# Turns of expert tiles: loops on three engines written out

## The diff under test

The loops over the turns on TensorE, ScalarE and VectorE become loops of the program that writes the code, so every turn is straight code with constant semaphore counts and addresses. The instructions of a turn and their order on each engine stay. The loops on GpSimd and SyncE stay.

```diff
@@ TensorE
             turn(0)
             turn(1)
             second_list()
-            with pe.Fori(2, TURNS1) as n:
+            for n in range(2, TURNS1):
                 turn(n)
             pe.wait_ge(s_list, 2)
-            with pe.Fori(TURNS1, TURNS - 1) as n:
-                turn(n)
-            turn(TURNS - 1, True)
+            for n in range(TURNS1, TURNS):
+                turn(n, n == TURNS - 1)
@@ ScalarE
-            for s in range(SLOTS):
-                hidden(0, s)
-            with act.Fori(1, TURNS) as n:
+            for n in range(TURNS):
                 for s in range(SLOTS):
                     hidden(n, s)
@@ VectorE
             turn(0, beside=second)
             turn(1, beside=second)
             second_list_copy()
-            with dve.Fori(2, TURNS1 - 1) as n:
+            for n in range(2, TURNS1 - 1):
                 turn(n)
             dve.wait_ge(s_list, 2)
-            with dve.Fori(TURNS1 - 1, TURNS - 1) as n:
-                turn(n)
-            turn(TURNS - 1, True)
+            for n in range(TURNS1 - 1, TURNS):
+                turn(n, n == TURNS - 1)
             result(TURNS - 1, SLOTS - 1)
```

## The program it belongs to

```python
probs = softmax(t @ gate_W + gate_b)
idx, gw = argmax(probs), max(probs)
hid = gelu(einsum('nd,edf->enf', t, W1) + b1)        # 128 -> 512, tanh form
out_all = einsum('enf,efd->end', hid, W2) + b2       # 512 -> 128
out = einsum('ne,end->nd', one_hot(idx), out_all) * gw
h = h + out
```

## The kernel as it stood

| | |
|---|---|
| timed, median of 3 | 1282.33 us |
| span of the profiled execution | 1309.9 us |
| TensorE matmuls busy | 1269.3 us, 97% |
| VectorE / ScalarE / GpSimd busy | 998.3 / 796.0 / 408.7 us |
| DMA queue q8, instructions | 122 packets, 2.00 MB |
| DMA queue q14, instructions | 48 packets, 0.39 MB |
| first transpose of the expert stage | at 1088.6 us |
| TensorE busy in 1200 to 1220 us | 20.00 of 20 us, granted clock 1.00 |
| TensorE busy in 1100 to 1120 us | 13.83 of 20 us, granted clock 0.95 |
| TensorE busy in 1120 to 1140 us | 19.85 of 20 us, granted clock 0.88 |
| eight matmuls at 1120.85 and 1122.55 us | 1.92 and 1.91 us |

### Its profile

One profiled execution on the slowest core, in us unless ns is written; L12 is line 12 of the kernel. 1 busy time (PEld: TensorE's weight loads), 2 busy tenths in 40 slices (PEclk: granted clock), 3 DMA queues, 4 the chain that ended last, 5 costly groups with the idle time before them and its releaser, 6 DMA issues.

```text
span 1309.9 us, 43267 instructions
## 1 busy us (share of the span) xinstructions
PE 1269.3 (97%) x15924; PEld 943.5 (72%) x15925; DVE 998.3 (76%) x2445; ACT 796.0 (61%) x1787; POOL 408.7 (31%) x268
## 2 busy tenths in 40 slices
PE   8999999999999999999999999999999876899998
PEld 6567777666777777667677666667776556899998
DVE  3678788878888887777777888877777866677776
ACT  2466666666666666666666666666666663456555
POOL 0000222222222222222222222222222156466666
PEclk9999999999999999999999999999999998899999
DMA  9422333333333333333333333333330013343332
GB/s 389 174 77 78 91 90 91 91 91 91 90 91 91 91 91 91 91 91 90 91 90 91 91 90 91 91 90 91 91 90 16 14 20 92 107 116 103 103 102 65
DMA packets 95146, 124.80 MB, mean 95 GB/s; under 512 B 56619, under 2 KB 77149, under 8 KB 94592
## 3 DMA queue, kind: packets, MB, share of 16 engines
q1 hardware_dynamic: 38400, 102.47, 24.6%
q0 software_dynamic: 56576, 19.93, 7.3%
HBM read 101.27 MB, written 20.82 MB: 93 GB/s over the span
## 4 chain that ended last, share of the span: by engine, by line
PE 81%; DVE 7%; issue 5%; DVEq 3%; ACT 1%; POOL 1%; DMA 1%; another core or an unknown queue 1%; SPq 0%; POOLq 0%; ACTq 0%
PE bank_emb L478 21%; PE bank_s L549 9%; PE bank_x L563 7%; PE bank_y L458 6%; PE bank_s L613 5%; PE bank_s L636 4%; PE bank_z L458 4%; PE bank_y L666 3%; PE bank_y L648 3%; DVEq L1839 2%; DVE home_x L1843 2%; PE bank_z L596 2%; PE bank_s L842 2%; PE bank_s L458 2%; PE bank_y L689 1%
## 5 line engine op out<-in xcount | busy, mean ns | idle before, releaser
L1906 POOL DMA_INDIRECT expert_rows<-row_sb,placei x128 | 275.9, 2156 | 569.0 <-issue 468.9
L478 PE MATMUL bank_emb<-home_x 128*128 128x256 f32 (+1 forms) x1216 | 338.6, 392 | 0.0
L478 PEld LDWEIGHTS bank_emb<-home_x 128*128 128x128 f32 (+1 forms) x1216 | 209.8, 189 | 82.7 <-issue 57.5
L1371 DVE TENSOR_TENSOR home_s<-bank_s,con 97x776 f32<-97x776 f32 x256 | 239.7, 958 | 21.5 <-PE bank_s L549 21.3
L1923 POOL DMA_INDIRECT out_tokens<-yo,tok x104 | 123.2, 1184 | 77.1 <-issue 55.5
L1388 DVE TENSOR_REDUCE mx<-bank_s 97x8 f32<-97x776 f32 x128 | 117.9, 963 | 36.3 <-PE bank_s L613 36.2
L1101 ACT ACTIVATE home_s<-bank_s 97x776 f32<-97x776 f32 x128 | 97.7, 815 | 58.6 <-PE bank_s L636 58.6
L549 PE MATMUL bank_s<-qm,xn 32*97 32x452 f32 x1024 | 131.1, 579 | 1.7 <-DVE vp L1378 1.2
L563 PEld LDWEIGHTS bank_x<-home_s,vp 97*32 97x32 f32 x4096 | 94.4, 110 | 32.8 <-issue 29.0
L563 PE MATMUL bank_x<-home_s,vp 97*32 97x97 f32 x4096 | 116.3, 249 | 1.2 <-DVE vp L1378 1.2
L842 PE MATMUL bank_s<-w2e,home_s 128*128 x832 | 111.6, 278 | 4.2 <-ACT home_s L1240 4.2
(11 more groups left out here) (295 smaller groups left out, 2402.1 us busy)
## 6 DMA issues: line engine op xcount, KB each, us to landing
home_x<-in_x_main SPq DMA_DIRECT2D x96, 768.0 KB, 4.5
home_x<-expert_rows SPq DMA_DIRECT2D x104, 129.0 KB
w1e<-in_exp_w SPq DMA_DIRECT2D x1, 2576.0 KB, 13.1
txt<-in_txt_t SPq DMA_DIRECT2D x32, 64.0 KB, 3.7
w2e<-in_exp_w SPq DMA_DIRECT2D x1, 2048.0 KB, 17.5
expert_rows<-row_sb,placei POOLq DMA_INDIRECT x128
out_tokens<-yo,tok POOLq DMA_INDIRECT x104
home_x<-in_x_tail SPq DMA_DIRECT2D x32, 48.0 KB, 3.4
```

Source lines behind the costliest of these rows:

```text
L478: mm = pe.matmul(banks["emb"][:, 0:NPG], wtok[0:k, c, :], x_sb[0:k, c, :], start=(c == 0), stop=(c == KC - 1))
L1371: ins = dve.tensor_tensor(sm[:, k % 2, 2 * h:2 * h + 2, :], pair(h), decay, ALU.mult)
L1906: pool.indirect_dma_start(out=rows[:, :], out_offset=bass.IndirectOffsetOnAxis(ap=placei[:, k, c:c + 1], axis=0), in_=row_sb[:, k, c, E:E ...
```

## Forecast, written ahead of the run

TensorE was taken to set the pace in the expert stage. From 1282.3 us, 2 for loops and 6.7 for ScalarE's loop entry came off, giving 1273.6, taken as 1275 because the profiled execution was longer; range 1267 to 1284.

## On the chip

Change in run time: -0.21%.

With the turns written out the kernel takes 1280.04 us (median of 22 runs, 1277.51 to 1282.87) where the kernel before takes 1283.12 us (22 runs, 1279.91 to 1286.21). The ratio is 0.9979 with a 95% interval of 0.9972 to 0.9985, so the kernel is 0.21% faster, by 1.9 to 3.6 us; the medians lie 3.1 us apart. The interval reaches to both sides of 0.2%. The forecast was a gain of 7.3 us; the time lies inside the range that was named, 1267 to 1284, but the gain is less than half of the one forecast.

What follows compares the result with a forecast made beforehand.

Steps and rivals of the forecast that it cites:

- TensorE sets the pace at about 1.9 us a tile: Expert stage, 13 turns: TensorE sets the pace, 1.90 us from transpose to transpose in the written-out last turn.
- The term for the loops, 2 us: TensorE's ten looped turns: each pays about 0.2 us for counters, branches and first waits, together about 2 us.
- The term for ScalarE's loop entry, 6.7 us: ScalarE's loop entry, tile 8: late code costs TensorE 4.2 us waiting plus 2.5 us slow matmuls; written-out code should lose most.
- VectorE and ScalarE have slack in every tile: Expert stage: nothing is added to matmuls, VectorE's copies or transfers, and VectorE and ScalarE have slack in every tile.
- The other side, code arriving late in straight turns: Eleven more straight turns: three late-code waits costing TensorE 6.7 us each give about 1294 us; slower by over 0.2%: 0.16.

## Review

### Why the prediction was right in direction and wrong in size

**The main cause.** The gain is the end of the loops on VectorE and TensorE. Turns 2 to 11 of the expert stage took 154.9 us with the loops and 151.85 us written out, in profiles of ordinary length; this is 3.06 us, and the timed medians differ by 3.1 us. Of it, 0.9 us lie in turn 2, in which the loops are entered, and 2.2 us in turns 3 to 11, where they jump back. Put back alone into the changed kernel, VectorE's loops cost 2.3 us in these turns (the kernel took 1283.19 us, ratio to the kernel before 0.9998, interval 0.9987 to 1.0008) and TensorE's 1.7 us (1281.89 us, 0.9985, 0.9975 to 0.9995). The timed intervals overlap, so that VectorE's cost more rests on one profile of each. With ScalarE's put back alone the kernel took 1279.71 us, no longer than with all of them gone. By the same profiles, writing out TensorE's loops and leaving VectorE's in would save 0.7 us, and the other way round 1.4 us; only both together bring the 3.06.

**That TensorE sets the pace at about 1.9 us a tile** was right for written-out turns: 15.17 us a turn after, 8 x 1.896, as in the last turn of the kernel before, which was written out already. For the looped turns it was not the whole truth. The 15.38 us that the prediction took for a looped turn came from VectorE's rows on the chain that ended last, and VectorE's own turn, jump included, is 8 x 1.87 + 0.38 = 15.34 us.

**The term for the loops, 2 us,** was of the right kind and one third too small: it measured 3.06 us. It came from one middle turn (15.38 against 15.20 us) times ten. The turn in which the loops are entered and the turns of the first jumps back pay more; in the second profile of the kernel before turns 2, 3 and 11 took 16.25, 15.75 and 15.68 us, where written out they take 15.35, 15.17 and 15.17. These three turns hold 2.0 of the 3.06 us.

**The term for ScalarE's loop entry, 6.7 us, was the step that failed.** The prediction read a standstill of ScalarE, 7.55 us at the first tile of its loop, as the loop's code coming late. It charged 4.2 us for TensorE's wait and 2.5 us for slow matmuls behind it. In a second profile of the very same kernel ScalarE enters that loop after 0.76 us, waiting for TensorE. With this loop alone put back into the changed kernel no turn from 2 to 11 changed by more than 0.01 us, and with it alone written out in the kernel before the ratio was 0.9996 (0.9984 to 1.0008). So the term measured nothing. The 2.5 us, too, had another source than code: TensorE's granted clock was 0.50 for some 6 us after it had been idle for 4.16 us, and 1.00 in the same turn of the second profile.

The standstill belonged to one execution of 1309.9 us, about 2% above all the timed ones. The prediction saw that it was longer and took off only 1.4 us for it; it should have asked whether a wait that occurs once, on something that the program doesn't order, can be a property of the kernel at all. Of the 27.6 us that separate this execution from the second profile, 19.8 lie ahead of the expert stage, spread over the groups of images (32.6 us each instead of 31.9), 1.1 in turn 0 and 6.5 in turn 1. What slowed it, and what ScalarE and VectorE waited for, stays open. That the forecast had the right sign and that the time fell into its range, 1267 to 1284 us, it owes to the small term; the large one, three quarters of the sum, was not there.

**"VectorE and ScalarE have slack in every tile"** was right for ScalarE and misleading for VectorE. Busy shares (76% and 61%) suggested it, but VectorE's tiles, register work and waits for its own operands included, follow each other in 1.87 us at best, against TensorE's 1.896. With VectorE's loops put back alone a delay of 0.38 us at the jump back can't be won back in the seven tiles that follow, about 0.16 us, and TensorE waits for the rest. With two turns to a pass of VectorE's loop the jump still takes its time (2.32 us between starts), but fifteen tiles follow it, and turns 3 to 8 took 15.17 us, as if written out.

**The other side, code arriving late in straight turns,** did not happen. Eighteen more packets of instructions were fetched, no engine of the stage waited for an unknown queue, and every turn from 3 to 11 took 15.16 or 15.17 us.

### What to carry to other kernels

Hold the span of a profiled execution against the timed runs before a rare wait in it is given a price: what repeats in every turn can be trusted, and what stands once in an execution that is 2% too long needs a second profile. Slack is the distance between two engines' own periods, not the idle share; where it is 0.02 us a tile, a loop's jump back of 0.4 us on the engine that isn't the bottleneck still costs the bottleneck 0.2 us a turn. Writing turns out removed that here, and so did two turns to a pass of VectorE's loop with all else written out. When two coupled engines both run loops, the gain of writing out one of them is not the cost of its loop alone.

### What the runs showed of the hardware that was not expected

A loop's jump back cost VectorE 0.38 us (2.25 us between tiles where 1.87 is usual), and TensorE 0.05 to 0.13 us a turn (15.21 to 15.29 against 15.17), while ScalarE's loop left the turns as they were. On TensorE the first jump back of each loop was dearer than the later ones: turns 3 and 11, the second passes, took 15.63 and 15.69 us with TensorE's loops put back alone. The costs of two engines' loops didn't add up: 1.7 and 2.3 us alone, 3.1 together. After 4.16 us in which TensorE did nothing its granted clock was 0.50 for some 6 us, with eight matmuls in 1.9 to 2.1 us where 1.06 is usual, so the standstill cost more than its own length.
